# The last 42 columns of both halves of the first FFN weight, projected as one group of 128 columns

## The chip, the cores and the metric

The kernel runs on one core of a Trainium2 chip. The metric is the device time of one execution in microseconds. The kernel before took 3598.71 us, the median of three runs (3593.77 to 3601.21).

## The reference: what is computed

Eight sequences of 256 tokens are embedded, pass one global attention layer (16 heads of 64, causal) and then six layers of a local transformer. One local layer is attention in windows of 64 tokens and a gated FFN:

```python
def ffn_layer(x, g, bln, W1, b1, W2, b2):
    mu = x.mean(-1, keepdims=True)
    var = ((x - mu) ** 2).mean(-1, keepdims=True)
    xn = (x - mu) / jnp.sqrt(var + 1e-05) * g + bln
    hg = xn @ W1 + b1
    a, gate = jnp.split(hg, 2, -1)
    return a * jax.nn.gelu(gate, approximate=False) @ W2 + b2
...
for i in range(DEPTH):
    x = attn_layer(shift_tokens(x), Wqkv[i], q_scale[i], k_scale[i], Wo[i]) + x
    x = ffn_layer(shift_tokens(x), ln_g[i], ln_b[i], W1[i], b1[i], W2[i], b2[i]) + x
```

The model width is 256 and the hidden width of the FFN is 682. W1 has 2 x 682 columns: the values `a` first, then the gates. 682 is five groups of 128 and a rest of 42.

## The kernel before

**Bodies.** Each engine runs the same list of 59 bodies: eight for the sequences of the global layer, 48 for those of six local layers, and three that empty the pipeline. A body is a software pipeline over sequences: it projects Q, K and V of sequence s (`b.q`), does the attention of sequence s - 1 (`b.a`), the norm and the up projection of the FFN of s - 2 (`b.f`) and its down projection of s - 3 (`b.d`). 48 bodies have an up projection of the FFN, one for each sequence and layer. The middle sequences of a layer run in a hardware loop; the bodies for the first three sequences of a layer and for its last are written out, since they also convert the next weights. The engines meet only through semaphores. The order of work inside a body is written out by hand for each engine in `local_step`.

**TensorE** (`local_step` of the tensor block). Work with pieces of the attention alternates with projections: `project(b, 0)` to `project(b, 11)` are the twelve chunks of Q, K and V, each six matmuls of 512 columns (L459 to L461). `turn_qk` and `turn_ps` are transposes, `scores` and `values` the attention's matmuls, `out_project` the output projection (L584). The up projection comes in six slots, `up(b, 0)` to `up(b, 5)`, each of two groups of W1 columns: slots 0 to 2 are gates, slots 3 to 5 values. A group is six matmuls (L630 to L632), since W1 and the input are each cut into a high and a low part and multiplied in three products, over two halves of the width. In slots 2 and 5 the second group has the 42 last columns. Slots 0 to 2 come one after another behind `turn_qk(b, 2)`; slot 3 follows `values(b, 1)`, slot 4 `project(b, 6)`, and slot 5 stands behind `values(b, 2)` and ahead of `project(b, 8)`, `project(b, 9)` and `out_project`. The slots write the PSUM banks `UP_BANK = (2, 1, 0, 2, 2, 2)`; `take` waits until the last reader of a bank is done. The output projection writes bank A2 as well, so it waits for the reader of slot 5.

**ScalarE.** `gelus(b, 0)` to `gelus(b, 2)` (L936) apply the Gelu to the gates, PSUM to G, two groups each, between two table loads (L921). Then come the copy of the transposed P (`evac_p(b, 1)`, L916) and the exponentials of the third head group (`exps(b, 2)`, L899). The chunks of Q, K and V leave PSUM at L838, L839, L844 and L845.

**VectorE.** `hidden(b, 3)` to `hidden(b, 5)` (L1283) add the bias to the values in PSUM and multiply by G, two groups each, in place. `maxima(b, 2)` (L1166, L1172) takes the maxima of the third head group; it stands behind `rotate(b, 3)` and `norms(b, 0)` and ahead of `evac_o(b, 1)` (L1275) and `hidden(b, 3)`. `scale_p` is L1191 and L1196; `add_attention` (L1298) closes the body. `normal_rest` (L1269) writes `xnl`, the low part of the input of `up`; `add_ffn` is L1305.

**GpSimd.** It adds the rotated halves (L1505), computes the norms by a power (L1514), scales Q and K (L1526) and forms the low parts of the weights: Wl at L1534, and W1l once a layer in `cut_w1` (L1541). ScalarE's part of that is L872. A layer's W1 arrives by one DMA, issued by the sync engine when the layer before has done its last up projection.

Of the kernel before, what the change touches and what calls it, by code (L numbers as in the profile page):

```python
# [25 lines left out]
SEQS, SEQ, DIM = 8, 256, 256  # L26
HEADS, DH = 16, 64
DEPTH, WINDOW = 6, 64
INNER = HEADS * DH
HID = 682  # L30
# [5 lines left out]
PAIRS = HEADS // 2  # L36
MT = -(-HID // P)
MLAST = HID - (MT - 1) * P
KEEP = 1.0 - 0.1
LOW = 32  # L40

# [61 lines left out]
def tower_kernel(nc, ids, emb_w, emb_u, wq, wk, wv, bqkv, wo, bo, l_wqkv, l_qk_scale, l_wo, l_par,  # L103
# [7 lines left out]
    with ctx:  # L111
        def sb(name, shape, dt=f32):
            return ctx.enter_context(nc.sbuf_tensor(name, shape, dt))
# [14 lines left out]
        Wo = sb("Wo", [P, PAIRS, DIM])  # L128
        with ExitStack() as before_stack:
            gu = before_stack.enter_context(nc.sbuf_tensor("gu", [P, SEQS * TT, DIM], f32))  # L130
        W1h = sb("W1h", [P, KD, 2 * HID], f32r)
        W2 = sb("W2", [P, MT, DIM])
        with ExitStack() as before_stack:
            hT = before_stack.enter_context(nc.sbuf_tensor("hT", [P, KD, SEQS, SEQ], f32))
        with ExitStack() as raw_weights:
            W1raw = raw_weights.enter_context(nc.sbuf_tensor("W1raw", [P, KD, 2 * HID], f32))
        W1l = sb("W1l", [P, KD, 2 * HID], f32r)
        G = sb("G", [P, MT, SEQ])

        tab = sb("tab", [P, TT, 4, DH])  # L140
# [291 lines left out]
        def _(pe):  # L432
# [5 lines left out]
            def take(bank, *read):  # L438

                for s, value in held[bank]:  # L440
                    pe.wait_ge(s, value)
                held[bank] = [read]
                return banks[bank]
# [174 lines left out]

            def up(b, slot):

                ps = take(f"A{UP_BANK[slot]}", *((a_gelu, 3 * b.n_f + slot + 1) if slot < 3 else (v_hid, 3 * b.n_f + slot - 2)))
                if slot == 0:
                    pe.wait_ge(g_w1l, b.f.layer + 1)
                    pe.wait_ge(v_xn, b.n_ln + 1)
                base = HID if slot < 3 else 0
                for m in (2 * (slot % 3), 2 * (slot % 3) + 1):
                    n = P if m < MT - 1 else MLAST
                    to, cols = ps[0:n, (m % 2) * SEQ:(m % 2 + 1) * SEQ], slice(base + m * P, base + m * P + n)
                    for k in range(KD):
                        mm(to, W1h[:, k, cols], xnh[:, k, :], start=(k == 0), stop=False)  # L630
                        mm(to, W1h[:, k, cols], xnl[:, k, :], start=False, stop=False)
                        last = mm(to, W1l[:, k, cols], xnh[:, k, :], start=False, stop=(k == KD - 1))  # L632
                last.then_inc(pe_w1, 1)

            def down(b, o):

                if o == 0:
                    take("A1", v_out, b.n_d + 1)
                    pe.wait_ge(w_2, 32 * (b.d.layer + 1))
                    pe.wait_ge(v_hid, 3 * (b.n_d + 1))  # L640
                for m in range(MT):
                    last = mm(A[1][:, o * SEQ:(o + 1) * SEQ], W2[:, m, o * P:(o + 1) * P], G[:, m, :],  # L642
                              start=(m == 0), stop=(m == MT - 1))
                if o == KD - 1:
                    last.then_inc(pe_w2, 1)

            def body(b):

                held["A0"] = [(a_q, NCH * b.n_q), (a_gelu, 3 * b.n_f)]
                held["A1"] = [(a_q, NCH * b.n_q), (v_out, b.n_d), (a_gelu, 3 * b.n_f)]  # L650
                held["A2"] = [(v_res, b.n_a), (v_hid, 3 * b.n_f)]
                if b.a:
                    held["T0"] = held["T1"] = [(a_pt, part(b, 0, 0))]
                if b.a is None or b.a.kind == "L":
                    local_step(b)
                else:
                    global_step(b)
# [166 lines left out]
        def _(act):  # L824
# [103 lines left out]
            def gelus(b, slot):  # L928
                act.wait_ge(pe_w1, 6 * b.n_f + slot + 1)
                act.wait_ge(pe_w2, b.n_f)  # L930
                act.wait_ge(v_bG, b.n_f + 1)
                if isinstance(b.n_f, int) and b.n_f == 0:
                    act.wait_ge(tail_zeroed, 2)
                for m in (2 * slot, 2 * slot + 1):
                    n = P if m < MT - 1 else MLAST
                    last = f(G[0:n, m, :], A[UP_BANK[slot]][0:n, (m % 2) * SEQ:(m % 2 + 1) * SEQ], ACT.Gelu,  # L936
                             bias=bG[0:n, m:m + 1])
                last.then_inc(a_gelu, 1)

            def body(b):  # L940
# [151 lines left out]
        def _(dve):  # L1092
# [130 lines left out]
            def norms(b, half):  # L1223

                if b.q.kind == "G":
                    return
                m = b.n_q - SEQS
                dve.wait_ge(v_rot, 8 * b.n_q + 4 * half + 4)
                v.tensor_scalar(ssq[:, half, :], ssq[:, half, :], 1e-24, None, ALU.max).then_inc(v_rn, 1)
# [41 lines left out]
            def evac_o(b, u):  # L1271
# [2 lines left out]
                dve.wait_ge(pe_wo, b.n_a)  # L1274
                v.tensor_copy(OT[:, 2 * u:2 * u + 2, :], O[:, :].rearrange("p (a q) -> p a q", a=2)).then_inc(v_ot, 1)  # L1275

            def hidden(b, slot):

                dve.wait_ge(pe_w1, 6 * b.n_f + slot + 1)
                dve.wait_ge(a_gelu, 3 * b.n_f + slot - 2)  # L1280
                for m in (2 * (slot - 3), 2 * (slot - 3) + 1):
                    n = P if m < MT - 1 else MLAST
                    last = v.scalar_tensor_tensor(  # L1283
                        G[0:n, m, :], A[UP_BANK[slot]][0:n, (m % 2) * SEQ:(m % 2 + 1) * SEQ],
                        par[0:n, ds(b.f.layer, 1), 4 + m], G[0:n, m, :], ALU.add, ALU.mult)
                last.then_inc(v_hid, 1)

            def add_attention(b):
# [67 lines left out]
            def local_step(b):  # L1356

                ffn = b.f is not None and b.f.kind == "L"
                first = b.q is not None and isinstance(b.q.seq, int) and b.q.seq == 0
                if b.a:  # L1360
                    evac_k(b, 0)
                if b.q:
                    take_rest(b)
                if b.a:
                    maxima(b, 0)
                    evac_k(b, 1)
                if b.f:
                    centre(b)
                if first and b.q.kind == "L":
                    layer_tables(b)  # L1370
                if b.a:
                    scale_p(b, 0)
                if b.d:
                    add_ffn(b)
                if ffn:
                    gate_biases(b)
                if b.f:
                    variance(b)
                if b.q:
                    rotate(b, 0)  # L1380
                if b.f:
                    root(b)
                if b.q:
                    rotate(b, 1)
                if b.f:
                    normalise(b)
                if b.q:
                    rotate(b, 2)
                if b.a:
                    maxima(b, 1)  # L1390
                if ffn:
                    affine(b)
                    normal_rest(b)
                if b.a:
                    evac_o(b, 0)
                    scale_p(b, 1)
                    evac_k(b, 2)
                if b.q:
                    rotate(b, 3)
                    norms(b, 0)  # L1400
                if b.a:
                    maxima(b, 2)
                    evac_o(b, 1)
                if ffn:
                    hidden(b, 3)
                if b.a:
                    scale_p(b, 2)
                    evac_k(b, 3)
                if b.q:
                    rotate(b, 4)  # L1410
                if ffn:
                    hidden(b, 4)
                if b.a:
                    maxima(b, 3)
                if b.q:
                    rotate(b, 5)
                if b.a:
                    evac_o(b, 2)
                if ffn:
                    hidden(b, 5)  # L1420
                if b.a:
                    scale_p(b, 3)
                if b.q:
                    rotate(b, 6)
                    rotate(b, 7)
                    norms(b, 1)
                if b.a:
                    evac_o(b, 3)
                    add_attention(b)
# [62 lines left out]
        def _(pool):  # L1492
# [44 lines left out]
            def cut_w1(b):  # L1537
                for k in range(KD):
                    pool.wait_ge(a_w1h, 2 * b.q.layer + k + 1)
                    for c in (slice(0, HID), slice(HID, 2 * HID)):  # L1540
                        last = p.tensor_tensor(W1l[:, k, c], W1raw[:, k, c], W1h[:, k, c].bitcast(f32), ALU.subtract)  # L1541
                last.then_inc(g_w1l, 1)
                if isinstance(b.q.layer, int) and b.q.layer == 0:
                    p.memset(G[:, MT - 1, :], 0.0).then_inc(tail_zeroed, 1)
# [89 lines left out]
```

## Time and profile before

| | |
|---|---|
| median of three runs | 3598.71 us |
| profiled execution: its time | 3601.66 us |
| profiled execution: its span | 3599.7 us |
| mean granted TensorE clock | 0.989 |
| TensorE busy | 3305.1 us (92%), 28064 matmuls |
| VectorE busy | 2586.4 us (72%) |
| ScalarE busy | 2180.3 us (61%) |
| GpSimd busy | 1761.4 us (49%) |

The profile is of one execution, taken by the hardware profiler. PE is TensorE's matmul row, PEld its weight loads, DVE is VectorE, ACT ScalarE, POOL GpSimd. Matmuls are pipelined: a row's duration is longer than the step from one start to the next, so the time that a matmul takes from TensorE is read from start to start. Idle time in brackets belongs to the engine just before the row, with what ended it. Times in the timelines are microseconds from the start of the span.

### The profile page before, as it was taken

What the parts mean: (1) busy time and instruction counts of PE and PEld (TensorE: products, weight loads), DVE (VectorE), ACT (ScalarE), POOL (GpSimd) and SP (SyncE); (2) the same over time, 40 slices, a digit from 0 to 9 for tenths busy, and PEclk for the clock granted to TensorE, in tenths of its full rate; (3) what the DMA queues carried; (4) which work ended last, traced back from release to release, by engine and by line L of the source; (5) the groups of instructions that cost most, each with busy time, mean ns of one, the idle gap of its engine ahead of it and who ended that gap; (6) DMA issues with size and microseconds to landing.
All of it is one profiled execution on the core that took longest, in us unless ns stands there. A gap on an engine that the chain in (4) does not pass through costs nothing.

```text
span 3599.7 us, 84161 instructions
## 1 busy us (share of the span) xinstructions
PE 3305.1 (92%) x28064; PEld 2816.3 (78%) x28064; DVE 2586.4 (72%) x7191; ACT 2180.3 (61%) x6607; POOL 1761.4 (49%) x1088
## 2 busy tenths in 40 slices
PE   3888888899999999999999999999999999999997
PEld 2666666688888888878888788888788887888886
DVE  6555455777777777777777877777777777777774
ACT  2555555665666665666666666656565656665653
POOL 6111113655555555565545555555564546655450
PEclk9999999999999999999999999999999999999999
DMA  4000001000010000001000100001000001000001
GB/s 108 4 4 3 6 15 31 31 2 0 0 40 13 25 1 0 18 24 36 1 0 0 41 29 9 0 0 30 23 25 1 0 0 40 29 9 0 0 0 48
DMA packets 45091, 58.36 MB, mean 16 GB/s; under 512 B 15632, under 2 KB 32012, under 8 KB 44696
## 3 DMA queue, kind: packets, MB, share of 16 engines
q1 hardware_dynamic: 43288, 50.78, 4.6%
q0 software_dynamic: 1536, 4.20, 0.4%
q8 instruction: 146, 2.39, 0.3%
q14 instruction: 121, 0.99, 0.1%
HBM read 50.77 MB, written 4.19 MB: 15 GB/s over the span
## 4 chain that ended last, share of the span: by engine, by line
PE 54%; ACT 20%; DVE 13%; issue 11%; ACTq 1%; DMA 0%; DVEq 0%; POOL 0%; POOLq 0%; SPq 0%
PE S L584 10%; PE A L459 6%; PE A L642 5%; PE A L461 5%; PE A L460 5%; ACT L921 3%; PE O L562 3%; DVE t L1218 3%; PE T L479 3%; ACT PT L916 3%; ACT Pr L899 3%; DVE qr L1214 2%; ACT Pr L902 2%; PE T L542 2%; PE S L630 2%
## 5 line engine op out<-in xcount | busy, mean ns | idle before, releaser
L1505 POOL TENSOR_TENSOR qr<-qr,t 128x512 f32<-128x512 f32 x448 | 593.8, 1326 | 1103.1 <-DVE t L1218 1103.1
L899 ACT ACTIVATE Pr<-Pr,nm 128x128 f32<-128x128 f32 x1536 | 594.6, 390 | 336.5 <-DVE nm L1172 336.5
L459 PE MATMUL A<-Wh,xsh 128*128 128x512 f32 x1344 | 579.4, 431 | 14.5 <-DVE xT L1305 12.8
L461 PE MATMUL A<-Wh,xsl 128*128 128x512 f32 x1344 | 533.6, 397 | 0.0
L460 PE MATMUL A<-Wl,xsh 128*128 128x512 f32 x1344 | 533.2, 397 | 0.0
L1514 POOL TENSOR_TENSOR rn<-ssq,minus_half 128x32 f32<-128x32 f32 x96 | 520.7, 5424 | 0.0
L1526 POOL TENSOR_TENSOR qr<-qr,rn 128x512 f32<-128x512 f32 x384 | 439.1, 1175 | 7.5
L584 PE MATMUL S<-OT,Wo 128*128 128x256 f32 x1792 | 415.3, 380 | 6.0 <-DVE G L1283 5.2
L916 ACT ACTIVATE PT<-T 128x512 f32<-128x512 f32 x480 | 261.7, 594 | 248.6 <-PE T L542 247.5
L1214 DVE TENSOR_TENSOR qr<-raw,tab 128x512 f32<-128x512 f32 x448 | 375.7, 839 | 13.1 <-ACT raw L845 12.6
L1196 DVE TENSOR_TENSOR Pr<-Pr,rr 128x512 f32<-128x512 f32 x448 | 373.9, 875 | 7.7
L584 PEld LDWEIGHTS S<-OT,Wo 128*128 128x128 f32 x1792 | 334.6, 190 | 56.9 <-DVE G L1283 6.1
L1275 DVE COPY OT<-O 128x512 f32<-128x512 f32 x224 | 154.0, 688 | 288.2 <-PE O L568 175.3
L1172 DVE CUSTOM_DVE_ANT_0 Pr<-S,mk 128x128 f32<-128x128 f32 x1536 | 339.1, 285 | 26.9 <-issue 26.9
L844 ACT ACTIVATE sq<-A 128x512 f32<-128x512 f32 x384 | 226.9, 591 | 205.4 <-PE A L461 205.2
L1218 DVE TENSOR_TENSOR t<-raw,tab 128x512 f32<-128x512 f32 x448 | 350.9, 783 | 0.0
L1497 POOL TENSOR_TENSOR ry<-rt,minus_half 128x2 f32<-128x2 f32 x56 | 39.1, 698 | 635.3 <-DVE rt L1120 635.3
L459 PEld LDWEIGHTS A<-Wh,xsh 128*128 128x128 f32 x1344 | 256.0, 190 | 81.0 <-DVE xT L1305 16.8
L562 PE MATMUL O<-PT,V 128*64 128x128 f32 x1792 | 282.4, 295 | 36.9 <-ACT PT L916 36.9
L838 ACT ACTIVATE Vm<-A 64x512 f32<-64x512 f32 x192 | 113.9, 593 | 311.7 <-PE A L461 311.1
L461 PEld LDWEIGHTS A<-Wh,xsl 128*128 128x128 f32 x1344 | 255.0, 190 | 59.6
L845 ACT ACTIVATE raw<-A 128x512 f32<-128x512 f32 x448 | 263.0, 592 | 58.9 <-PE A L461 52.4
(147 smaller groups left out, 8019.6 us busy)
## 6 DMA issues: line engine op xcount, KB each, us to landing
Wraw<-in_l_wqkv SPq DMA_DIRECT2D x72, 256.0 KB, 2.9
W1raw<-in_l_w SPq DMA_DIRECT2D x6, 1364.0 KB, 5.8
Wo<-in_l_wo SPq DMA_DIRECT2D x6, 1024.0 KB, 5.6
W<-in_l_w SPq DMA_DIRECT2D x6, 640.0 KB
kept<-hT SPq DMA_DIRECT2D x8, 256.0 KB, 2.5
qr<-kept SPq DMA_DIRECT2D x1, 2048.0 KB, 7.8
tab<-in_tab_l SPq DMA_DIRECT2D x6, 256.0 KB, 3.2
Wraw<-in_wq SPq DMA_DIRECT2D x4, 256.0 KB, 5.9
```

The source lines that it names most:

```text
L459: mm(ps[:, :], xsh[:, k, toks], Wh[:, k, kind, cols], start=(k == 0 and b.q.kind == "L"), stop=False)
L460: mm(ps[:, :], xsh[:, k, toks], Wl[:, k, kind, cols], start=False, stop=False)
L461: last = mm(ps[:, :], xsl[:, k, toks], Wh[:, k, kind, cols], start=False, stop=(k == KD - 1))
L562: mm(to[:, 0:P], V[:, 0, cols], p[:, 0, :], start=True, stop=True)
L584: last = mm(ps[:, m * SEQ:(m + 1) * SEQ], Wo[:, a, m * P:(m + 1) * P], OT[:, a, :], start=(a == 0 and m == 0), stop=(a == PAIRS - 1), skip ...
L899: last = f(x, x, ACT.Exp, bias=nm[:, u % 2, i:i + 1], scale=-1.0, accum_out=rs[:, u % 2, i:i + 1])
L1196: v.tensor_tensor(x, x, r[:, :, a, :, None].to_broadcast((P, 2, TT, P)), ALU.mult).then_inc(v_p, 1)
L1214: v.tensor_tensor(qr[:, t, kind, half * HALF:(half + 1) * HALF].rearrange("p (h d) -> p h d", d=DH), r.rearrange("p (h d) -> p h d", d=DH) ...
L1218: v.tensor_tensor(t2[:, slot % 2, :].rearrange("p (h x d) -> p h x d", x=2, d=32), r.rearrange("p (h x d) -> p h x d", x=2, d=32)[:, :, :: ...
L1505: p.tensor_tensor(chunk(slot), chunk(slot), t2[:, slot % 2, :], ALU.add).then_inc(g_add, 1)
L1514: p.tensor_tensor(rn[:, half, :], ssq[:, half, :], minus_half[:, 0:1].to_broadcast((P, 4 * 8)), ALU.pow).then_inc(g_rn, 1)
L1526: p.tensor_tensor(x, x, rn[:, half, i * 8:(i + 1) * 8, None].to_broadcast((P, 8, DH)), ALU.mult).then_inc(g_rot, 1)
```

## The change

The 42 last columns of the values and the 42 last columns of the gates become one group of 128 columns: the values in columns 0 to 41, the gates in columns 64 to 105, zeros between. The host lays W1 out so: 640 value columns, 640 gate columns, then this group; W1 has 1408 columns in place of 1364, and the gate biases of the last group are also copied to partitions 64 to 105. Slot 2 projects the joint group into bank A0, with 128 columns where it had 42; slot 5 keeps only its first group. The last Gelu reads PSUM partitions 64 to 105 and writes G at partitions 0 to 41. The product for the last group moves out of `hidden(b, 5)` into a new VectorE step, `hidden_rest`, between `norms(b, 0)` and `maxima(b, 2)`; it waits for slot 2 and for the last Gelu, and bank A0 is free when it is done. The counter `v_hid` goes to four a body.

```diff
+FULL = (MT - 1) * P
+W1N = 2 * FULL + P
...
-        W1h = sb("W1h", [P, KD, 2 * HID], f32r)
+        W1h = sb("W1h", [P, KD, W1N], f32r)
...
             def up(b, slot):
 
-                ps = take(f"A{UP_BANK[slot]}", *((a_gelu, 3 * b.n_f + slot + 1) if slot < 3 else (v_hid, 3 * b.n_f + slot - 2)))
+                n_h = 4 * b.n_f
+                ps = take(f"A{UP_BANK[slot]}", *((a_gelu, 3 * b.n_f + slot + 1) if slot < 2 else (v_hid, n_h + slot - 1)))
...
-                base = HID if slot < 3 else 0
+                base = FULL if slot < 3 else 0
                 for m in (2 * (slot % 3), 2 * (slot % 3) + 1):
-                    n = P if m < MT - 1 else MLAST
-                    to, cols = ps[0:n, (m % 2) * SEQ:(m % 2 + 1) * SEQ], slice(base + m * P, base + m * P + n)
+                    if slot == 5 and m == MT - 1:
+                        break
+                    at = base + m * P if m < MT - 1 else 2 * FULL
+                    to, cols = ps[:, (m % 2) * SEQ:(m % 2 + 1) * SEQ], slice(at, at + P)
...
-                    n = P if m < MT - 1 else MLAST
-                    last = f(G[0:n, m, :], A[UP_BANK[slot]][0:n, (m % 2) * SEQ:(m % 2 + 1) * SEQ], ACT.Gelu,
-                             bias=bG[0:n, m:m + 1])
+                    n, rows = (P, slice(0, P)) if m < MT - 1 else (MLAST, slice(DH, DH + MLAST))
+                    last = f(G[0:n, m, :], A[UP_BANK[slot]][rows, (m % 2) * SEQ:(m % 2 + 1) * SEQ], ACT.Gelu,
+                             bias=bG[rows, m:m + 1])
...
+            def gated(b, slot, m, n):
+                at = (m % 2) * SEQ
+                return v.scalar_tensor_tensor(G[0:n, m, :], A[UP_BANK[slot]][0:n, at:at + SEQ],
+                                              par[0:n, ds(b.f.layer, 1), 4 + m], G[0:n, m, :], ALU.add, ALU.mult)
+
+            def hidden_rest(b):
+
+                dve.wait_ge(pe_w1, 6 * b.n_f + 3)
+                dve.wait_ge(a_gelu, 3 * b.n_f + 3)
+                gated(b, 2, MT - 1, MLAST).then_inc(v_hid, 1)
+
             def hidden(b, slot):
 
                 dve.wait_ge(pe_w1, 6 * b.n_f + slot + 1)
                 dve.wait_ge(a_gelu, 3 * b.n_f + slot - 2)
-                for m in (2 * (slot - 3), 2 * (slot - 3) + 1):
...
+                for m in range(2 * (slot - 3), min(2 * (slot - 3) + 2, MT - 1)):
+                    last = gated(b, slot, m, P)
                 last.then_inc(v_hid, 1)
...
                 if b.q:
                     rotate(b, 3)
                     norms(b, 0)
+                if ffn:
+                    hidden_rest(b)
                 if b.a:
                     maxima(b, 2)
                     evac_o(b, 1)
...
-                    for c in (slice(0, HID), slice(HID, 2 * HID)):
+                    for c in (slice(0, W1N // 2), slice(W1N // 2, W1N)):
...
+    gates = tiles(b1[:, HID:])
+    gates[DH:DH + MLAST, :, MT - 1] = gates[0:MLAST, :, MT - 1].copy()
+    rest = np.zeros((DEPTH, DIM, 2, DH), w1.dtype)
+    rest[..., 0:MLAST] = np.stack([w1[:, :, FULL:HID], w1[:, :, HID + FULL:]], 2)
+    w1 = np.concatenate([w1[:, :, 0:FULL], w1[:, :, HID:HID + FULL], rest.reshape(DEPTH, DIM, P)], 2)
```

## Rows read from the trace of the kernel before

**Rows 1.** Page, part 4: shares of the chain that ended last, by engine.
```profile
PE 54%; ACT 20%; DVE 13%; issue 11%; ACTq 1%; DMA 0%; DVEq 0%; POOL 0%; POOLq 0%; SPq 0%
```

**Rows 2.** Busy time by stretch: one steady body (length, engines, clock, DMA).
```profile
2309.95:2369.95 60.00, 58.03 (x505) 50.24 (x505) 45.55 (x136) 37.81 (x114) 31.34 (x19) 1.00 0.00 0
```

**Rows 3.** Table of waits, whole span: us in total, times, longest.
```profile
DVE xT L1298 <- PE S L584: 194.3, 48, 4.2
...
PE S L630 <- DVE xnl L1269: 59.0, 46, 2.8
...
PE S L584 <- DVE G L1283: 5.2, 11, 1.0
```

**Rows 4.** Timeline of TensorE in that body: start, us, line, operation, shape.
```profile
2330.52 0.28 PE L630 MATMUL S<-xnh,W1h 128*128 128x256 f32 x1
...
2330.87 0.28 PE L630 MATMUL S<-xnh,W1h 128*42 128x256 f32 x1
...
2331.58 0.39 PE L459 MATMUL A<-Wh,xsh 128*128 128x512 f32 x1
...
2334.36 3.62 PE L584 MATMUL S<-OT,Wo 128*128 128x256 f32 x16
```

**Rows 5.** Timeline of VectorE in that body.
```profile
2310.55 1.29 DVE L1196 TENSOR_TENSOR Pr<-Pr,rr 128x512 f32<-128x512 f32 x2
...
2316.66 0.06 DVE L1166 MEMSET gate<- 128x1 f32 x1 [2.22 <-PE S L513]
...
2319.81 0.69 DVE L1275 COPY OT<-O 128x512 f32<-128x512 f32 x1 [1.33 <-PE O L568]
2321.52 0.88 DVE L1283 SCALAR_TENSOR_TENSOR G<-S,par,G 128x256 f32<-128x256 f32 x2 [1.01 <-PE S L632]
...
2322.54 2.55 DVE L1196 TENSOR_TENSOR Pr<-Pr,rr 128x512 f32<-128x512 f32 x2
...
2332.80 0.86 DVE L1283 SCALAR_TENSOR_TENSOR G<-S,par,G 128x256 f32<-128x256 f32 x2
```

**Rows 6.** Timeline of ScalarE in that body.
```profile
2314.14 1.54 ACT L936 ACTIVATE G<-A,bG 128x256 f32<-128x256 f32 x4
...
2318.06 0.40 ACT L899 ACTIVATE Pr<-Pr,nm 128x128 f32<-128x128 f32 x1
...
2323.69 0.59 ACT L838 ACTIVATE Vm<-A 64x512 f32<-64x512 f32 x1 [1.00 <-PE A L461]
...
2326.49 0.59 ACT L838 ACTIVATE Vm<-A 64x512 f32<-64x512 f32 x1 [1.59 <-PE A L461]
```

**Rows 7.** Timeline of GpSimd in that body.
```profile
2315.55 5.42 POOL L1514 TENSOR_TENSOR rn<-ssq,minus_half 128x32 f32<-128x32 f32 x1
2321.05 4.95 POOL L1526 TENSOR_TENSOR qr<-qr,rn 128x512 f32<-128x512 f32 x4
```

**Rows 8.** Timelines of GpSimd, VectorE and TensorE, third body of a layer.
```profile
2169.27 6.82 POOL L1541 TENSOR_TENSOR W1l<-W1raw,W1h 128x682 fp32r<-128x682 f32 x4
...
2175.09 2.15 DVE L1196 TENSOR_TENSOR Pr<-Pr,rr 128x512 f32<-128x512 f32 x2
...
2178.08 0.51 PE L459 MATMUL A<-Wh,xsh 128*128 128x512 f32 x1 [1.05 <-DVE xT L1305]
```

**Rows 9.** Timeline of VectorE in the second-last body with an up projection.
```profile
3540.34 0.87 DVE L1283 SCALAR_TENSOR_TENSOR G<-S,par,G 128x256 f32<-128x256 f32 x2 [0.61 <-PE S L632]
```

**Rows 10.** Groups by line and shape: busy us, mean ns of one | idle before.
```profile
L630 PEld LDWEIGHTS A<-xnh,W1h 128*128 128x128 f32 x288 | 55.0, 191 | 0.0
...
L630 PEld LDWEIGHTS A<-xnh,W1h 128*42 128x42 f32 x96 | 11.2, 117 | 0.0
...
L936 ACT ACTIVATE G<-A,bG 42x256 f32<-42x256 f32 x48 | 22.6, 470 | 0.0
...
L1172 DVE CUSTOM_DVE_ANT_0 Pr<-S,mk 128x128 f32<-128x128 f32 x1536 | 339.1, 285 | 26.9 <-issue 26.9
```

**Rows 11.** Line 1283 by itself: duration ns, min/median/max.
```profile
L1283 DVE SCALAR_TENSOR_TENSOR G<-S,par,G x288: 462/473/485, 740.1 to 3578.3; 128x256 f32<-128x256 f32 x144
```

More of the change, by code:

```diff
@@ L135, in tower_kernel @@
         with ExitStack() as raw_weights:
-            W1raw = raw_weights.enter_context(nc.sbuf_tensor("W1raw", [P, KD, 2 * HID], f32))
-        W1l = sb("W1l", [P, KD, 2 * HID], f32r)
+            W1raw = raw_weights.enter_context(nc.sbuf_tensor("W1raw", [P, KD, W1N], f32))
+        W1l = sb("W1l", [P, KD, W1N], f32r)
         G = sb("G", [P, MT, SEQ])
@@ L639, in down @@
                     pe.wait_ge(w_2, 32 * (b.d.layer + 1))
-                    pe.wait_ge(v_hid, 3 * (b.n_d + 1))
+                    pe.wait_ge(v_hid, 4 * (b.n_d + 1))
                 for m in range(MT):
@@ L647, in body @@
             def body(b):
-                held["A0"] = [(a_q, NCH * b.n_q), (a_gelu, 3 * b.n_f)]
+                held["A0"] = [(a_q, NCH * b.n_q), (v_hid, 4 * b.n_f)]
                 held["A1"] = [(a_q, NCH * b.n_q), (v_out, b.n_d), (a_gelu, 3 * b.n_f)]
-                held["A2"] = [(v_res, b.n_a), (v_hid, 3 * b.n_f)]
+                held["A2"] = [(v_res, b.n_a), (v_hid, 4 * b.n_f)]
                 if b.a:
@@ L1280, in hidden @@
                 dve.wait_ge(a_gelu, 3 * b.n_f + slot - 2)
-                for m in (2 * (slot - 3), 2 * (slot - 3) + 1):
[L1282 to L1285, printed above, removed]
+                for m in range(2 * (slot - 3), min(2 * (slot - 3) + 2, MT - 1)):
+                    last = gated(b, slot, m, P)
                 last.then_inc(v_hid, 1)
@@ L1608, in tiles @@
         return halves(padded, P)
-    b1 = x["L0_ffn_b1"]
+    b1, w1 = x["L0_ffn_b1"], x["L0_ffn_W1"]
+    gates = tiles(b1[:, HID:])
[3 more added lines that the diff above has]
+    w1 = np.concatenate([w1[:, :, 0:FULL], w1[:, :, HID:HID + FULL], rest.reshape(DEPTH, DIM, P)], 2)
     params = np.concatenate([halves(x["L0_ffn_ln_g"], P), halves(x["L0_ffn_ln_b"], P), tiles(b1[:, :HID]),
-                             tiles(b1[:, HID:]), halves(x["L0_ffn_b2"], P)], 2)
+                             gates, halves(x["L0_ffn_b2"], P)], 2)
     arrays = {
@@ L1620 @@
         "l_qk_scale": np.stack([x["L0_ffn_q_scale"], x["L0_ffn_k_scale"]], 1).reshape(DEPTH, 1, -1),
-        "l_wo": x["L0_ffn_Wo"], "l_par": params, "l_w1": x["L0_ffn_W1"], "l_w2": x["L0_ffn_W2"],
+        "l_wo": x["L0_ffn_Wo"], "l_par": params, "l_w1": w1, "l_w2": x["L0_ffn_W2"],
         **constants(),
```

## The prediction

> **What bounds the kernel now.** I read the chain that ended last first [rows 1]. TensorE carries 54% of it, ScalarE 20% and VectorE 13%. So TensorE is the first candidate, but not everywhere: a third of the chain runs through the other two. To see where, I cut out one body of the steady loop, from the first matmul of `up` to the same matmul one body later: 60.00 us, TensorE busy 58.03, VectorE 45.55, ScalarE 37.81, GpSimd 31.34 [rows 2]. The table of waits then says who holds TensorE up [rows 3]: once in nearly every body it waits for `xnl` ahead of slot 0 of `up` (59.0 us in 46 waits), and 11 times for `hidden` ahead of the output projection. In the other direction VectorE waits 194.3 us in 48 waits, about 4 us a body, for the last matmul of the output projection. That settles the order of cause: at the end of every body VectorE stands idle until TensorE is done, and the work behind it, `xnl` included, starts from there.
>
> I followed the chain through the steady body. It runs on TensorE alone from slot 3 of `up` to the third projection of the next body; then through ScalarE (evacuation, exponentials, Gelu between its two table loads, copy of P) and VectorE back to TensorE at the second `values`. Slot 5, where the change takes matmuls out, lies in the TensorE stretch; slot 2 lies beside the ScalarE stretch. A microsecond taken out of slot 5 therefore moves all that follows, unless a release that does not move along stops TensorE.
>
> **The change part by part.**
>
> *Six matmuls fewer.* In slot 5 the six 42-column matmuls start at 2330.87 and the next projection at 2331.58 [rows 4]: 0.71 us. They go altogether: 0.71 us off TensorE's stretch in each of 48 bodies.
>
> *Slot 2 widens from 42 to 128 columns.* The three matmuls from 2330.52 to 2330.87 have 128 columns and take 0.35 us, the six of 42 columns 0.71: 0.117 and 0.118 each [rows 4]. The step is the same, so the wider group costs nothing measurable; bounds 0 and 0.07 us a load, the difference between 117 and 191 ns of a weight load [rows 10]. I take 0, since the loads of 191 ns sit behind matmuls that step by 0.117.
> The Trainium skill, in "TensorE: Matmul & The Clock Gate", section "LDWEIGHTS (loading the stationary operand)", says that a weight load takes time by its columns, which speaks against this part. The load rows agree in kind (117 against 191 ns); the matmul steps do not show it. By the page alone slot 2 would cost six times (128 − 42)/1.2 ns, an estimate of 0.43 us a body, and the saving would fall to 0.28; by the row it stays 0.71.
>
> *The VectorE step that moves.* `hidden` of slot 5 loses its second instruction: the pair takes 0.86 us and one takes 0.473 [rows 5, 11], so the release of the output projection comes 0.39 us earlier. The same work reappears as `hidden_rest`, ahead of `maxima(b, 2)`, where VectorE sits idle for 2.22 us until 2316.66 [rows 5]. It now waits for the third Gelu pair, which ends at 2314.14 + 1.54 = 2315.68 [rows 6]; 0.47 later it is done, at about 2316.2, and `maxima` starts as before. If the Gelu ends later, `maxima(b, 2)`, `evac_o(b, 1)` and `hidden(b, 3)` queue behind it, and behind them ScalarE's third set of exponentials and TensorE's slot 4. That cover is not thin: after `maxima` VectorE idles again, 1.33 us before `evac_o` and 1.01 before `hidden(b, 3)` [rows 5]. In the first body of a layer a weight cut stands ahead of the Gelus on ScalarE, and `maxima` may start about half a microsecond late; it is absorbed there. Price: 0.
>
> *The Gelu that reads partitions 64 to 105.* The 42-row Gelu takes 470 ns [rows 10]; its rows move, not its size. Below: no gain; above: bounded by the weight of six Gelus on the chain, so a doubling would cost 0.47 a body. No row shows an activation that writes other partitions than it reads; I take 0, as the same instruction in the nearest row.
>
> *The bank A0.* The seventh projection now waits for `hidden_rest` instead of the Gelu. That projection stands behind slot 3 and four transposes more, and the Gelu's end plus 0.47 is long past by then: 0.
>
> *The weights grow by 3%.* 704 elements for 682 in GpSimd's W1l subtraction, 6.82 us for four [rows 8]: +0.22 us once a layer. This falls in the layer's third body, where GpSimd's end at 2176.09 frees the VectorE pair that took 2.15 us, and TensorE's second projection waits 1.05 us on what VectorE does next [rows 8]. GpSimd's own chain starts at the last `rotate`, which moves by the 0.39 of `hidden`, not by 0.71. So the bodies just before a layer's third body keep only 0.39 − 0.22 = about 0.18 us. The load itself (one DMA a layer, 3% more bytes) is issued half a body before it is used: 0.
>
> *What TensorE meets 0.71 us earlier.* The output projection starts at 2334.36, to become 2333.65 [rows 4]; `hidden(b, 5)` ends at 2332.80 + 0.47 = 2333.27 [rows 5]. It holds by 0.38 us. All later waits of the stretch release from TensorE's own work of the same body, up to the 4 us idle of VectorE at its end. In the 11 bodies where TensorE already waits for `hidden` [rows 3] the release moves by 0.39, so that is their gain. One of these 11 is the second-last body, where `hidden(b, 5)` itself waits 0.61 for slot 5 [rows 9]: 0.61 + 0.39 = 1.0. The last body has neither projections nor an attention of its own; there slot 5 and the shorter `hidden` add, 0.71 + 0.39 = 1.1.
>
> **The sum.** 48 bodies − 11 − the last = 36, of which five precede the third body of layers 2 to 6. 31 × 0.71 = 22.0; 5 × 0.18 = 0.9; 10 × 0.39 = 3.9; the last two 2.1; less 0.2 for the longer weight cut of the first layer: 28.7 us. The profiled execution took 3601.66 us (span 3599.7, the other 2 us around it do not change): 3573.0. It lies 2.95 us above the median of the runs, 3598.71, and I forecast the median: 3570.0, its own range 3564 to 3575.
>
> **Rivals.**
>
> *A smaller gain: VectorE becomes the gate in all bodies.* For: it is so in 11 of 48 already, and the cover left is 0.38 us, less what a semaphore takes. Against: nothing ahead of `hidden(b, 5)` on VectorE gets later, so the cover has no reason to shrink further. Then 46 × 0.39 − 5 × 0.21 + 2.1 − 0.2 = 18.8 us: 3580.
>
> *No change: the saving lands in a wait.* TensorE arrives earlier and waits longer for `xnl`. For: 59.0 us of that wait. Against: VectorE's 4 us idle at the body's end [rows 3], which says that `xnl` starts from TensorE. It would give 3598.
>
> *Slower: `hidden_rest` is locked out by GpSimd.* It falls inside GpSimd's power instruction of 5.42 us [rows 7]. If VectorE had to stand aside until 2320.97, `maxima` would start at 2321.4 and, one maximum of 0.285 us later [rows 10], the exponentials, now at 2318.06, 3.7 us late; ScalarE's idle 1.00 and 1.59 [rows 6] absorbs 2.6, so `values(b, 2)` comes 1.1 late, against 0.71 saved: +0.4 in 36 bodies, 3613. It decides from a delay of 3.3 us. For: the VectorE pair at 2322.54 takes 2.55 us while GpSimd scales (2321.05 to 2326.0) [rows 5, 7], about twice the 1.29 of the pair at 2310.55 [rows 5]. Against: the `hidden` pair at 2321.52 ran in the same GpSimd stretch in 0.88, and 288 of them lie between 462 and 485 ns [rows 11].
> The Trainium skill, in "SBUF — State Buffer", section "Who interferes with whom", gives the rule: VectorE and GpSimd share a port pair, and an instruction with two SBUF inputs, or in a two-port mode, is blocked for a whole GpSimd instruction. By it the pair at 2322.54, with both inputs in SBUF, must lose and `hidden_rest`, with one input in PSUM, must not; the trace agrees on both. Taken more widely, for every VectorE instruction, the rule would give the 3613 above.
>
> *A larger gain.* The loss before the third bodies does not happen (+2.6 us) and the layer changes, at which engines stand still for reasons that the profile does not show, fall well: about 33 us, 3565 or a little under.
>
> **How the numbers follow.** Forecast 0.70, smaller gain 0.15, larger 0.05, no change 0.05, slower 0.05. The range takes in the forecast's own range, the larger gain, and the smaller one: 3562 to 3581; no change and slower stay out. A measurement of this kernel tells 0.2%, 7.2 us, from no change: faster 0.90, same 0.05, slower 0.05.
>
> **What would show it.** Right: 288 matmuls fewer, none of 42 columns; the steady body 59.29 us; the wait for `xnl` unchanged at about 1.3 us; an instruction of `hidden_rest` near 0.47 us in VectorE's gap before `maxima(b, 2)`, with that gap cut into two; `hidden(b, 5)` a single one; the wait of TensorE for `hidden` in the same ten bodies, longer by about 0.3. Wrong: a wait of the output projection in all bodies (smaller gain); the wait for `xnl` near 2 us (no change); a `hidden_rest` that ends with GpSimd's power instruction, or a 42-row Gelu well over 0.47 (slower). The prediction fails at its root if VectorE's idle at the end of the body shrinks by what TensorE saves.

## The result, and the profile after

The changed kernel takes 3586.81 us (median of 8 runs, 3582.28 to 3591.15); the kernel before took 3598.37 us beside it (8 runs, 3593.77 to 3601.26). The ratio is 0.9969, with a 95% interval of 0.9960 to 0.9977: faster by 11.6 us, where 28.7 were forecast and the range ended at 3581. The profiled execution is the fastest of the eight, 3582.28 us with a span of 3580.5. All readings below are therefore taken body by body.

One steady body of the changed kernel, from its first matmul of `up` to the next one, answers to [rows 2]. The columns are the length and the busy time of TensorE, its weight loads, VectorE, ScalarE and GpSimd, then the clock and the DMA's part.

```profile
2363.30:2422.96 59.66, 57.24 (x498) 49.34 (x499) 45.86 (x136) 38.06 (x114) 31.34 (x19) 1.00 0.00 0
```

It is 0.34 us shorter than before, not 0.71. The table of waits (us, times, longest) shows what did not change and what did; under its last row is the same wait in the table of the kernel before.

```profile
DVE xT L1311 <- PE S L586: 194.1, 48, 4.2
...
PE S L635 <- DVE xnl L1274: 59.9, 48, 2.8
...
PE O L564 <- ACT PT L921: 52.7, 93, 1.9
```

```profile
PE O L562 <- ACT PT L916: 36.9, 94, 1.6
```

VectorE still stands idle for TensorE at the end of each body, and TensorE waits for `xnl` as before [rows 3]. But TensorE now waits 15.8 us more for the copy of P ahead of `values`. The timeline of TensorE shows both sides of the account: the wait at 2371.95, and slot 5 with six matmuls, the next projection 0.12 us behind the last of them.

```profile
2371.95 0.40 PE L564 MATMUL O<-PT,V 128*64 128x128 f32 x2 [0.80 <-ACT PT L921]
...
2383.73 0.39 PE L635 MATMUL S<-xnh,W1h 128*128 128x256 f32 x1
...
2384.42 0.28 PE L637 MATMUL S<-xnh,W1l 128*128 128x256 f32 x1
2384.54 0.39 PE L461 MATMUL A<-Wh,xsh 128*128 128x512 f32 x1
```

The copy of P is ScalarE's work behind the Gelus; between them stand a table load and a one-column activation that uses the new table first, called the warming activation here. ScalarE's timeline in that body, and under it lines of the kernel before:

```profile
2367.50 1.69 ACT L941 ACTIVATE G<-A,bG 128x256 f32<-128x256 f32 x4
2369.20 1.28 ACT L926 ACT_TABLE_LOAD   x1
2370.50 0.20 ACT L926 ACTIVATE warm<-minus_half 128x1 f32<-128x1 f32 x1
2370.72 1.08 ACT L921 ACTIVATE PT<-T 128x512 f32<-128x512 f32 x2
2371.70 0.40 ACT L904 ACTIVATE Pr<-Pr,nm 128x128 f32<-128x128 f32 x1
```

```profile
2315.70 1.28 ACT L921 ACT_TABLE_LOAD   x1
2316.99 0.20 ACT L921 ACTIVATE warm<-minus_half 128x1 f32<-128x1 f32 x1
2317.10 1.06 ACT L916 ACTIVATE PT<-T 128x512 f32<-128x512 f32 x2
```

The last four Gelus take 1.69 us where they took 1.54 [rows 6], and the copy of P starts 0.22 us behind the start of the warming activation where it was 0.11. A step is the time from the start of one instruction to the start of the next. By medians over the 48 bodies (47 with a copy of P), the step from the fifth Gelu to the sixth grew from 357 to 504 ns, and that from the warming activation to the copy from 109 to 229. The instructions did not become longer: the 42-row Gelu takes 472 ns, 470 before [rows 10].

```profile
L941 ACT ACTIVATE G<-A,bG 42x256 f32<-42x256 f32 x48 | 22.6, 472 | 0.6
```

What changed is when they start. Before, both started about 0.1 us ahead of their predecessor's end; now the sixth Gelu starts 12 ns behind that end and the copy 25 ns behind. That is 0.147 + 0.120 = 0.27 us a body, on a stretch that the forecast itself had put on the chain.

VectorE did as forecast: `hidden_rest` (first row) fills the gap of [rows 5] ahead of `maxima(b, 2)`, and `hidden(b, 5)` (last row) is one instruction.

```profile
2369.22 0.47 DVE L1284 SCALAR_TENSOR_TENSOR G<-A,par,G 42x256 f32<-42x256 f32 x1 [1.41 <-ACT G L941]
2369.84 0.06 DVE L1171 MEMSET gate<- 128x1 f32 x1
...
2386.46 0.47 DVE L1284 SCALAR_TENSOR_TENSOR G<-S,par,G 128x256 f32<-128x256 f32 x1
```

### The profile page after: what moved, and what is told of

Read it like the earlier page. It is cut to its first block, busy times and chain, and to the rows that moved or that the text cites. A ratio compares the mean times of both kernels' runs of the same rounds, so it can differ in the third digit from the quotient of the medians.

```text
span 3580.5 us, 83814 instructions
## 1 busy us (share of the span) xinstructions
PE 3272.0 (91%) x27776; PEld 2778.7 (78%) x27776; DVE 2585.5 (72%) x7191; ACT 2192.2 (61%) x6607; POOL 1765.6 (49%) x1088
## 4 chain that ended last, share of the span: by engine, by line
PE 53%; ACT 20%; DVE 13%; issue 12%; ACTq 1%; DMA 0%; DVEq 0%; POOL 0%; POOLq 0%; SPq 0%
PE S L586 10%; PE A L461 6%; PE A L647 5%; PE A L463 5%; PE A L462 5%; ACT L926 3%; DVE t L1223 3%; PE O L564 3%; PE T L481 3%; ACT Pr L904 3%; DVE qr L1219 3%; ACT PT L921 2%; ACT Pr L907 2%; PE T L544 2%; ACT raw L850 2%
```

## The experiments

Theory H: the Gelu that starts at partition 64 doesn't overlap its predecessor (it is "held"), and the next activation that reads PSUM, back at partition 0, is held too. Its rivals: TensorE saves less than 0.71 us (M); the product moved on VectorE costs something (V); an activation that writes other partitions than it reads is slow (S). Each ratio is to the kernel before, with its 95% interval; the body lengths are medians over the 30 steady bodies between the layers' ends, the steps medians over all bodies that have them.

**1. The halves exchanged.** The joint group holds the gates in columns 0 to 41 and the values in 64 to 105.

```diff
-                    n, rows = (P, slice(0, P)) if m < MT - 1 else (MLAST, slice(DH, DH + MLAST))
-                    last = f(G[0:n, m, :], A[UP_BANK[slot]][rows, (m % 2) * SEQ:(m % 2 + 1) * SEQ], ACT.Gelu,
-                             bias=bG[rows, m:m + 1])
+                    n = P if m < MT - 1 else MLAST
+                    last = f(G[0:n, m, :], A[UP_BANK[slot]][0:n, (m % 2) * SEQ:(m % 2 + 1) * SEQ], ACT.Gelu,
+                             bias=bG[0:n, m:m + 1])
...
-                at = (m % 2) * SEQ
-                return v.scalar_tensor_tensor(G[0:n, m, :], A[UP_BANK[slot]][0:n, at:at + SEQ],
+                at, x, g = (m % 2) * SEQ, DH if n < P else 0, 0 if n < P else 0
+                return v.scalar_tensor_tensor(G[0:n, m, :], A[UP_BANK[slot]][x:x + n, at:at + SEQ],
...
-    rest[..., 0:MLAST] = np.stack([w1[:, :, FULL:HID], w1[:, :, HID + FULL:]], 2)
+    rest[..., 0:MLAST] = np.stack([w1[:, :, HID + FULL:], w1[:, :, FULL:HID]], 2)
...
```

> The joint group with its halves exchanged: gates in columns 0 to 41, values in columns 64 to 105. The last Gelu reads PSUM from partition 0 like the five before it, and the VectorE step reads the values from partition 64. Theory H (on ScalarE an activation whose PSUM rows start at another partition than those of the last PSUM read doesn't start before its predecessor has ended, and the next one back at partition 0 neither: 0.15 and 0.12 us a body, both on the chain): step from the fifth to the sixth Gelu back from 504 to 357 ns, from the warming activation to the copy of P from 229 to 109 ns, steady body 59.66 - 0.27 = 59.39 us, time 36 to 46 bodies x 0.27 less than the 3586.8 of the changed kernel: 3574 to 3577. Rival M (the six matmuls left out save only 0.35 us of TensorE): body 59.66, 3587. Rival V (the product moved on VectorE costs the other half): body 59.66, 3587.

Measured: 3575.68 us, ratio 0.9941 (0.9927 to 0.9954). The length of a steady body, and ScalarE's timeline in it:

```profile
2359.34:2418.70 59.36, 57.40 (x498) 49.57 (x499) 46.21 (x136) 37.78 (x114) 31.37 (x19) 1.00 0.00 0
```

```profile
2363.53 1.54 ACT L941 ACTIVATE G<-A,bG 128x256 f32<-128x256 f32 x4
...
2366.38 0.20 ACT L926 ACTIVATE warm<-minus_half 128x1 f32<-128x1 f32 x1
2366.49 1.06 ACT L921 ACTIVATE PT<-T 128x512 f32<-128x512 f32 x2
```

The steps are back at 356 and 109 ns, and the wait of `values` for the copy at 38.8 us. The same matmuls and the same `hidden_rest` now give 0.63 us a body, so neither M nor V can hold the missing part; 0.29 of it lay in which half of the group the Gelu reads.

**2. The change without its saving.** Slot 5 projects its 42 columns again, and VectorE multiplies them behind slot 5.

```diff
...
-                    if slot == 5 and m == MT - 1:
-                        break
                     at = base + m * P if m < MT - 1 else 2 * FULL
-                    to, cols = ps[:, (m % 2) * SEQ:(m % 2 + 1) * SEQ], slice(at, at + P)
+                    n = MLAST if slot == 5 and m == MT - 1 else P
+                    to, cols = ps[0:n, (m % 2) * SEQ:(m % 2 + 1) * SEQ], slice(at, at + n)
...
-                for m in range(2 * (slot - 3), min(2 * (slot - 3) + 2, MT - 1)):
-                    last = gated(b, slot, m, P)
+                for m in (2 * (slot - 3), 2 * (slot - 3) + 1):
+                    last = gated(b, slot, m, P if m < MT - 1 else MLAST)
...
...
-                if ffn:
-                    hidden_rest(b)
```

> The change without its saving: W1 laid out as in the changed kernel, slot 2 with 128 columns and the last Gelu from partitions 64 to 105, but slot 5 projects its 42 columns as before and VectorE multiplies them in the step behind slot 5 as before. Theory H: steady body 60.00 + 0.27 = 60.27 us, 3598.4 + 10 to 12 = 3608 to 3611. Rivals M and V: nothing that costs is left, body 60.00, 3598 to 3600.

Measured: 3614.79 us, ratio 1.0045 (1.0032 to 1.0059); 504 and 227 ns.

```profile
2380.78:2441.12 60.34, 58.07 (x505) 50.22 (x505) 45.24 (x136) 38.05 (x114) 31.34 (x19) 1.00 0.00 0
```

H is right in kind and low in size: +0.34 a body, of which 0.29 are there when `values(b, 1)` starts. Without the layer changes the bodies of this profile sum to 14.6 us (30 × 0.34, five of 0.45, the last two 2.0, the gated ones 0.1); the medians differ by 17.6. The 3 us between were not traced.

**3. Only the six matmuls left out.** The kernel before without slot 5's second group; the last 42 columns of the values are left out of the computation.

```diff
                 for m in (2 * (slot % 3), 2 * (slot % 3) + 1):
+                    if slot == 5 and m == MT - 1:
+                        break
```

> The kernel before without the six 42-column matmuls of slot 5 and nothing else changed; the last 42 columns of the values are left out of the computation, VectorE's step reads what the bank held. Theory H: the six matmuls are worth 0.71 us of TensorE; the output projection is held by the end of the VectorE step at about 0.65, so steady body 59.30 to 59.36 us, no gain in the ten bodies where that step already gates, 36 x 0.64 = 23 us less: 3575. Rival M: body 59.66, 3585. Rival V: as H.

Measured: 3579.04 us, ratio 0.9949 (0.9935 to 0.9962). The body, then from the table of waits the weight load of the output projection on `hidden(b, 5)`:

```profile
2362.77:2422.25 59.48, 57.49 (x499) 49.45 (x499) 45.11 (x136) 37.82 (x114) 31.53 (x19) 1.00 0.00 0
```

```profile
PEld S L584 <- DVE G L1285: 19.9, 36, 1.6
```

The projection behind slot 5 starts 0.71 us earlier: the saving is what it was said to be, and M falls. The body keeps 0.55 of it (at least 0.64 was expected), because the output projection now runs into VectorE's pair of products. This wait is new in 29 bodies (7 before, 36 here): it appears once TensorE arrives earlier, so the shorter `hidden(b, 5)` is part of the change's gain.

**4. The Gelu also writes from partition 64.**

```diff
-                    last = f(G[0:n, m, :], A[UP_BANK[slot]][rows, (m % 2) * SEQ:(m % 2 + 1) * SEQ], ACT.Gelu,
+                    last = f(G[rows, m, :], A[UP_BANK[slot]][rows, (m % 2) * SEQ:(m % 2 + 1) * SEQ], ACT.Gelu,
...
```

> The changed kernel with the last Gelu writing G at partitions 64 to 105, where it reads them in PSUM; VectorE's step takes G from there. Theory H (where the PSUM rows start): as the changed kernel, Gelu step 504 ns, body 59.66 us, 3587. Rival S (what costs is that an activation writes other partitions than it reads): Gelu step 357 ns, body 59.39, 3575.

Measured: 3584.53 us, ratio 0.9966 (0.9952 to 0.9979), body 59.66, 504 and 227 ns. A difference between the partitions read and written isn't needed: S falls as the cause of these steps.

```profile
2369.61 1.69 ACT L941 ACTIVATE G<-A,bG 128x256 f32<-128x256 f32 x4
...
2372.61 0.20 ACT L926 ACTIVATE warm<-minus_half 128x1 f32<-128x1 f32 x1
2372.84 1.09 ACT L921 ACTIVATE PT<-T 128x512 f32<-128x512 f32 x2
```

**5. The kernel before, only writing G at partitions 64 to 105.**

```diff
-                    n = P if m < MT - 1 else MLAST
-                    last = f(G[0:n, m, :], A[UP_BANK[slot]][0:n, (m % 2) * SEQ:(m % 2 + 1) * SEQ], ACT.Gelu,
+                    n, g = (P, 0) if m < MT - 1 else (MLAST, DH)
+                    last = f(G[g:g + n, m, :], A[UP_BANK[slot]][0:n, (m % 2) * SEQ:(m % 2 + 1) * SEQ], ACT.Gelu,
...
-                        par[0:n, ds(b.f.layer, 1), 4 + m], G[0:n, m, :], ALU.add, ALU.mult)
+                        par[0:n, ds(b.f.layer, 1), 4 + m], G[g:g + n, m, :], ALU.add, ALU.mult)
```

> The kernel before, with one thing changed: the last Gelu reads PSUM partitions 0 to 41 as before but writes G at partitions 64 to 105, from where VectorE's step of slot 5 takes it. Theory H (the partition at which the PSUM rows start decides): Gelu step 357 ns, from the warming activation to the copy of P 109 ns, steady body 60.00 us, 3597. Rival S (the partition at which the activation writes, or a difference between the two): Gelu step 504 ns, body 60.15 to 60.34, 3603 to 3612.

Measured: 3605.92 us, ratio 1.0027 (1.0017 to 1.0036), body 60.15; the Gelu's step is 504 ns, the copy's 109.

```profile
2378.89 1.68 ACT L936 ACTIVATE G<-A,bG 128x256 f32<-128x256 f32 x4
...
2381.89 0.20 ACT L921 ACTIVATE warm<-minus_half 128x1 f32<-128x1 f32 x1
2382.00 1.07 ACT L916 ACTIVATE PT<-T 128x512 f32<-128x512 f32 x2
```

H as stated was too narrow: with its input where it was, the Gelu is held when it writes from partition 64. Whether that is because the output moved, or because it then lies at other partitions than the input, this experiment doesn't separate. But the copy of P, which reads where the Gelus read, isn't held now; half of the cost is gone (0.15 for 0.27). VectorE pays as well: its pair of products, the second of which now reads G from partition 64, takes 0.97 us for 0.86. In the steady bodies nothing waits for it; the five in which the output projection already waited for it are 0.10 us longer.

**6. The warming activation reads PSUM.**

```diff
+                x = minus_half[:, :]
+                if i == 1 and b.a:
+                    act.wait_ge(pe_pt, part(b, 1, 0) + 1)
+                    x = T[0][:, 0:1]
-                f(warm[:, :], minus_half[:, :], kind).then_inc(a_warm, 1)
+                f(warm[:, :], x, kind).then_inc(a_warm, 1)
```

> The changed kernel, but the activation that warms the second table reads a column of the transposed P in PSUM from partition 0 instead of a column of SBUF; its result is used by nobody in either. Theory H with memory of the last PSUM read: the return from partition 64 to 0 then falls on this activation, behind the table load, and the copy of P behind it starts as before the change: Gelu step stays 504 ns, from the warming activation to the copy of P 109 instead of 227 to 229 ns, steady body 59.66 - 0.12 = 59.54 us, 36 to 46 bodies x 0.12 = 4 to 6 us less than the changed kernel: 3580 to 3582. Rival T (the copy of P is late because of what it waits for, or of the table load): 227 ns, 59.66 us, 3586.

Measured: 3576.96 us, ratio 0.9943 (0.9927 to 0.9960), body 59.50.

```profile
2364.65 1.69 ACT L945 ACTIVATE G<-A,bG 128x256 f32<-128x256 f32 x4
2366.35 1.28 ACT L930 ACT_TABLE_LOAD   x1
2367.65 0.17 ACT L930 ACTIVATE warm<-T 128x1 f32<-128x1 f32 x1
2367.72 1.08 ACT L921 ACTIVATE PT<-T 128x512 f32<-128x512 f32 x2
2368.82 0.40 ACT L904 ACTIVATE Pr<-Pr,nm 128x128 f32<-128x128 f32 x1
```

The Gelu stays held (1.69 us), the copy does not: the return to partition 0 now falls on an activation that stands behind the table load anyway. This separates two explanations of the late copy: what it waits for is unchanged, only what ScalarE last read in PSUM is another. It gives 0.04 more than expected, since the warming activation takes 171 ns instead of 203 when it reads PSUM and the copy follows after 68 instead of 109.

Another activation is held in its place. The first exponential behind the copy of P (last row) starts 25 ns behind the copy's end, a step of 629 ns; in all nine other kernels the step is 476 to 477, and in the changed kernel it started 0.1 us ahead of that end. It is the first since the last Gelu to read SBUF, since the warming activation no longer does, and what that Gelu had read in SBUF is its bias, at partitions 64 to 105. In experiment 8, where the warming activations read PSUM too and that bias starts at partition 0, the exponential isn't held (477 ns). By elimination, then, the start of the bias counts as well, for the next reader of SBUF; no run moved the bias alone. Held so late, it costs little: experiment 1's body of 59.37, plus 0.15 for the Gelu and less 0.04, makes 59.48.

**7. The last two Gelus exchanged.**

```diff
-                for m in (2 * slot, 2 * slot + 1):
+                for m in (2 * slot, 2 * slot + 1) if slot < 2 else (MT - 1, MT - 2):
```

> The changed kernel with the last two Gelus exchanged: the one from partition 64 is the fifth, a full one from partition 0 the sixth. Theory H: both are held, the step to the fifth is 504 ns and that to the sixth 482 to 504, and the copy of P is not (109 ns): 0.15 + 0.13 to 0.15 = 0.28 to 0.30 in place of 0.15 + 0.12, steady body 59.66 to 59.70 us, 3585 to 3588. Rival L (one delay that belongs to the last Gelu or to the 42 rows, and a copy of P that is late for another reason): one step of 504 and 229 ns to the copy of P, body 59.66.

Measured: 3584.43 us, ratio 0.9965 (0.9953 to 0.9976), body 59.64; steps of 508 and 483 ns to the fifth and the sixth Gelu, and 109 to the copy.

```profile
2366.22 1.82 ACT L941 ACTIVATE G<-A,bG 128x256 f32<-128x256 f32 x4
...
2369.36 0.20 ACT L926 ACTIVATE warm<-minus_half 128x1 f32<-128x1 f32 x1
2369.47 1.06 ACT L921 ACTIVATE PT<-T 128x512 f32<-128x512 f32 x2
```

Two activations pay, the one that goes to partition 64 and the next that comes back, wherever they stand; the sixth here is a full one of 128 rows. A delay that belongs to the 42 rows or to the last place is excluded.

**8. A version that beats both.** Experiment 1, with both warming activations reading PSUM.

```diff
+                x = minus_half[:, :]
+                if i == 0:
+                    act.wait_ge(pe_w1, 6 * b.n_f + 1)
+                    x = A[UP_BANK[0]][:, 0:1]
+                elif b.a:
+                    act.wait_ge(pe_pt, part(b, 1, 0) + 1)
+                    x = T[0][:, 0:1]
```

> The kernel with the halves exchanged, and both warming activations read a column of PSUM from partition 0 (that of slot 0's bank, and that of the transposed P). Where only the second one did, it took 171 in place of 203 ns, the copy of P started 68 in place of 109 ns behind it, and the steady body was 0.04 us shorter than the held Gelu alone explains. If ScalarE's stretch is on the chain from the first table load to the copy of P: 68 ns behind both, steady body 59.37 - 2 x 0.04 = 59.29 us, 36 to 46 bodies x 0.08 = 3 to 4 us less than 3575.7: 3572 to 3573. If the first Gelu waits for TensorE instead: only the second counts, 59.33 us, 3574. If the shorter second one was chance: 59.37, 3576.

Measured: 3570.99 us, ratio 0.9927 (0.9913 to 0.9940): 28.4 us less than the kernel before, body 59.31.

```profile
2352.60:2411.87 59.27, 57.20 (x499) 49.30 (x499) 46.27 (x136) 37.74 (x114) 31.36 (x19) 1.00 0.00 0
```

```profile
2355.97 0.17 ACT L933 ACTIVATE warm<-S 128x1 f32<-128x1 f32 x1
2356.04 0.83 ACT L948 ACTIVATE G<-S,bG 128x256 f32<-128x256 f32 x2
...
2359.61 0.17 ACT L933 ACTIVATE warm<-T 128x1 f32<-128x1 f32 x1
2359.68 1.08 ACT L921 ACTIVATE PT<-T 128x512 f32<-128x512 f32 x2
```

Both steps of 109 ns are 68, and the body is 0.07 us shorter for 0.08 of these two: ScalarE's stretch from the first table load to the copy of P is on the chain.

## Why the prediction was wrong

**The step that failed** is the one on "the Gelu that reads partitions 64 to 105", priced 0 "as the same instruction in the nearest row", with 0.47 us as its upper bound. Its premise "its rows move, not its size" holds. What costs is that it moves: 0.147 us at the Gelu and 0.120 at the copy of P behind it. The sign set for it, a 42-row Gelu well over 0.47 us, couldn't show this: its duration stayed at 472 ns. The difference between the changed kernel and experiment 1, which agrees with it in everything else on TensorE and ScalarE, is 0.63 − 0.34 = 0.29 us a body. The text looked for a row with an activation that writes other partitions than it reads and found none; the property to look for was an activation that starts at another partition than the one ahead of it. The trace of before had it. The copies to Vm at 2323.69 and 2326.49 [rows 6] take partitions 64 to 127 the first time and 0 to 63 the second, and these are the copies to V, from partition 0, behind them:

```profile
2324.30 0.60 ACT L839 ACTIVATE V<-A 128x512 f32<-128x512 f32 x1
...
2326.99 0.58 ACT L839 ACTIVATE V<-A 128x512 f32<-128x512 f32 x1
```

0.61 us behind the first, 0.50 behind the second: 0.11 us for the return to partition 0, in a place where ScalarE had just been idle. The Trainium skill, "VectorE: DVE Perf Modes", section "Two Vector instructions with no wait between them", gives a model of this for VectorE: an instruction starts only when all earlier ones have ended if its input from a memory starts in another group of 32 partitions than the last input from there, or its output in another than the last output into that memory. Read for ScalarE, it fits the activations followed here in all ten kernels. Held were the Gelu at 64, by input or by output (504 ns in experiments 2, 4, 5 and 6); the next reader of PSUM (227 to 229 ns, or 483 in experiment 7), but not in experiment 5, where the input had not moved; and the exponential of experiment 6, behind the bias at 64. Only starts at 0 and 64 occur here. In the changed kernel the Gelu's rows in PSUM and its bias start at 64 together; which of the two held the Gelu itself was not separated.

**What held, and what each term became.** The bodies are measured in the profiled executions, from first matmul of `up` to the next, 47 lengths; the table has their means.

| term | forecast | changed kernel | experiment 1 |
|---|---|---|---|
| steady bodies | 31 × 0.71 = 22.0 | 30 × 0.34 = 10.2 | 30 × 0.63 = 18.8 |
| bodies before a layer's third | 5 × 0.18 = 0.9 | 5 × −0.20 = −1.0 | 5 × 0.11 = 0.6 |
| bodies gated by `hidden(b, 5)` | 10 × 0.39 = 3.9 | 5 × 0.37 = 1.8 | 5 × 0.37 = 1.9 |
| last two | 2.1 | 1.2 | 1.9 |

- *Slot 5 less six matmuls*: 28064 − 27776 = 288 fewer, and 0.69 to 0.71 us from slot 5's start to the projection behind it. At the end of the body 0.63 are left in experiment 1; the other 0.08 go in steps of about 0.02 on the way and weren't followed.
- *Slot 2's widening*: `values(b, 1)` in experiment 1 starts when it did before: 0, as priced.
- *`hidden_rest`, A0 and the GpSimd rival*: right. It takes 0.47 us in the gap, not GpSimd's 5.42; `maxima` starts no later.
- *The third bodies of a layer*: the GpSimd step as priced; the loss from 0.18 to −0.20 is the Gelu again, experiment 1 has 0.11.
- *The gated bodies*: 0.37 for 0.39, and the same 0.37 with or without the held Gelu, since they follow VectorE. TensorE's wait for `hidden`, foretold 0.3 us longer in each of the ten bodies, is that in experiment 1 (7.7 us in 11 waits for 5.2 before), but the changed kernel, late by the Gelu, has 5.9. The other five bodies counted there end at a layer change. They take 64.34 to 67.08 us in the trace of before and 63.13 to 64.64 after, 5.5 us less in all. The body of 67.08 takes 63.68 to 65.54 in the nine other profiles, and experiment 5, slower in all other groups of bodies, has 2.8 us less there, so about half of the 5.5 can be scatter between executions.

Without these five, the terms of the changed kernel come to 10.2 − 1.0 + 1.8 + 1.2 = 12.2 us, near the 11.6 of the medians. The smaller-gain rival gave 3580 by another mechanism, VectorE as the gate in all bodies; that did not occur (such waits in 11 bodies, as before [rows 3]), although experiment 3 shows that it would have, had `hidden(b, 5)` kept its second product.

## What to carry to other kernels

When an edit moves an instruction to other partitions, price its neighbours too: look in the trace for the step from start to start of instructions whose rows start elsewhere than those ahead of them, not for the duration of the moved one, which doesn't change. Where two halves of a tile can be exchanged, give the start at partition 0 to the engine on the chain and let the one with an idle gap take the other. A cost that can't be avoided can be put on an instruction that stands behind a table load, as experiment 6 did for the rows in PSUM; the bias, in SBUF, has to be looked at by itself.

## What had not been expected of the hardware

A one-column activation took 171 ns with its input in PSUM and 203 with it in SBUF, and its successor followed after 68 and 109 ns (experiments 6 and 8). In the seven kernels whose slot 2 has 128 columns, the matmuls of slots 0 to 2 stepped by 0.113 us in some bodies (17 of 48 in the changed kernel, 16 in experiment 1, 8 in experiment 7) and by 0.117 to 0.118 in the others; in the three with 42 columns, the kernel before and experiments 3 and 5, no body did. It makes 0.15 us of TensorE's time ahead of `values(b, 1)`, which waits for ScalarE, so it gave nothing. Why it differs from body to body was not found.
